# Expert tiles taken block by block instead of chunk by chunk, with results stored at the rows' slots

### What does this kernel compute?

```python
def step(buf, q_i):                        # scan over tokens 64..255
    ki = jnp.concatenate([buf, zeros((B, 1, D))], axis=1)
    alpha = jax.nn.softmax(jnp.einsum('bwd,d->bw', q_i[:, None, :] * ki, w2_w) + w2_b[0], axis=1)
    v_i = jnp.einsum('bwd,bw->bd', ki, alpha)
    return (jnp.concatenate([buf[:, 1:, :], v_i[:, None, :]], axis=1), v_i)
...
h = _layernorm(x) * (1 + ca) + sa
x = x + ga * attention(h)                  # y = tanh(v) * h + h, then a layer norm
h = _layernorm(x) * (1 + cb) + sb
# router: two highest of 8 logits, softmax over the two
# expert e: relu(h @ W1[e] + b1[e]) @ W2[e] + b2[e], W1[e] is 128x512, W2[e] is 512x128
x = x + gb * (gate1 * expert1(h) + gate2 * expert2(h))
```

### What was edited?

A table is now made after every block. It takes as many tiles as are sure to be full by then (1 after the first block of a chunk, 8 after each other block); the partial ones stay for the next block of the chunk, and the last block takes 14 more. The chunks are 4, 4, 3, 4 and 1 blocks, so that there are 163 tiles instead of 170. There are three pairs of DRAM tensors, reused between chunks. A tile's result goes to the same rows as its input had, so the gathers use the scatter's slots; the result tensors (42,624 rows of 512 bytes together) are zeroed at the start by DMAs that ScalarE issues, and the first tile's store waits for them. Inside a scan step the tiles are spread over 14 ticks, with 8 to 12 in a step, from step 0 on; the ReLU is split into two halves at two ticks. The remaining 45 tiles come one per tick from step 12 on, where the epilogue's ticks are closer together. The results of blocks 10 to 15 have buffers of their own, in the tile h_T.

```diff
-CHUNKS = ((0, 3), (3, 3), (6, 3), (9, 3), (12, 3), (15, 1))
+CHUNKS = ((0, 4), (4, 4), (8, 3), (11, 4), (15, 1))
 NCH = len(CHUNKS)
+REGION_OF = (0, 1, 0, 1, 2)
+NREG = 3
 LAST = {blk0 + nb - 1: n for n, (blk0, nb) in enumerate(CHUNKS)}
 CHUNK_OF = {blk: n for n, (blk0, nb) in enumerate(CHUNKS) for blk in range(blk0, blk0 + nb)}
-NT = [2 * G * nb + E - 1 for _, nb in CHUNKS]
-TILE0 = [sum(NT[:n]) for n in range(NCH + 1)]
-NTILES = TILE0[NCH]
-MAXT = max(NT)
+RTILES = [max(G * nb + 1 for n, (_, nb) in enumerate(CHUNKS) if REGION_OF[n] == r) for r in range(NREG)]
+REGION = [128 * k for k in RTILES]
+SPARE = E - 1
+NROWS = [E * rows + 128 * SPARE for rows in REGION]
+QUOTA = [(1 if blk == CHUNKS[CHUNK_OF[blk]][0] else 8) + (14 if blk in LAST else 0) for blk in range(NBLK)]
+TILE0 = [sum(QUOTA[:blk]) for blk in range(NBLK + 1)]
+NTILES = TILE0[NBLK]
+TILE_BLK = [blk for blk in range(NBLK) for _ in range(QUOTA[blk])]
+MAXQ = max(QUOTA)
 MAXJ = max(G * nb for _, nb in CHUNKS)
-REGION = [TOK * nb + 128 for _, nb in CHUNKS]
-DUMMY = 128 * E
-ROW0 = [sum(E * r + DUMMY for r in REGION[:n]) for n in range(NCH + 1)]
-NROWS = ROW0[NCH]
-WORDS = [(nt + 7) // 8 for nt in NT]
-WORD0 = [sum(WORDS[:n]) for n in range(NCH + 1)]
-NWORDS = WORD0[NCH]
+WORDS = [(q + 7) // 8 for q in QUOTA]
+WORD0 = [sum(WORDS[:blk]) for blk in range(NBLK + 1)]
+NWORDS = WORD0[NBLK]
 RING = 8
-LEAD = 5
 WRING = 4
-
 
 
 TICKS = 21
...
-TILE_TICKS = {
-    0: ((1, 2, 10), (2, 2, 10), (3, 2, 11)),
-    1: ((4, 2, 10), (5, 2, 10), (6, 2, 11)),
-    2: ((7, 2, 10), (8, 2, 10), (9, 2, 11)),
-    3: ((10, 2, 14), (11, 2, 14), (12, 2, 3)),
-    4: ((13, 0, 31),),
-    5: ((13, 31, 15),),
-}
-COMBINE = {5: (0, 1), 6: (2,), 8: (3, 4), 9: (5,), 11: (6, 7), 12: (8,), 13: (9, 10, 11, 12, 13, 14)}
-REST = (15,)
-
-TILE_AT = {}
-for _n, _runs in TILE_TICKS.items():
-    _at = [_s * TICKS + _t + _i for _s, _t, _k in _runs for _i in range(_k)]
-    assert len(_at) == NT[_n]
-    for _i, _u in enumerate(_at):
-        assert _u not in TILE_AT
-        TILE_AT[_u] = TILE0[_n] + _i
-TILE_CHUNK = [n for n in range(NCH) for _ in range(NT[n])]
-TAIL_TICKS = max(TILE_AT) - (FINAL + 1) * TICKS + 1
+PER_BLOCK = {0: 9, 1: 8, 2: 11, 3: 12, 4: 8, 5: 8, 6: 11, 7: 12, 8: 8, 9: 11, 10: 12, 11: 8}
+COMBINE = {5: (0, 1), 6: (2, 3), 9: (4, 5), 10: (6, 7), 12: (8, 9, 10), 13: (11, 12, 13, 14, 15)}
+OWN = 10
+
+TICK_OF = [s * TICKS + STEP0 + 14 * k // n for s, n in PER_BLOCK.items() for k in range(n)]
+DENSE0 = len(TICK_OF)
+TICK_OF += [FINAL * TICKS + STEP0 + k for k in range(NTILES - DENSE0)]
+TILE_AT = {u: i for i, u in enumerate(TICK_OF)}
+assert len(TILE_AT) == NTILES and TILE0[14] < DENSE0 + 9
+
+
+def at_stage(sparse, dense):
+
+    return {u + (dense if i >= DENSE0 else sparse): i for u, i in TILE_AT.items()}
+
+
+X_AT = at_stage(1, 1)
+HIDDEN_AT = at_stage(2, 2)
+RELU_A_AT = at_stage(3, 3)
+RELU_B_AT = at_stage(4, 3)
+OUTPUT_AT = at_stage(5, 4)
+DONE_AT = at_stage(6, 5)
+STORE_AT = at_stage(7, 6)
+READY = {0: 0, 1: 0, **{blk: (blk - 2) * TICKS + 14 for blk in range(2, NBLK)}}
+LOAD_AT, WEIGHTS_AT = {}, {}
+for _i, _u in enumerate(TICK_OF):
+    LOAD_AT.setdefault(max(_u - 6, min(_u - 1, READY[TILE_BLK[_i]])), []).append(_i)
+    WEIGHTS_AT.setdefault(max(_u - 2, min(_u - 1, READY[TILE_BLK[_i]])), []).append(_i)
+TAIL_TICKS = max(STORE_AT) - (FINAL + 1) * TICKS + 1
 
 
 def ticks_of(s):
...
+def epilogue_ticks(s):
+
+    return (5, 8, 9, 12) if s == FINAL else (STEP0 + 8, STEP0 + 14, STEP0 + 15, STEP0 + TB)
...
-    xs_dram = nc.dram_tensor("xs_dram", [NROWS, D], F32, kind="Internal").ap()
-    y_dram = nc.dram_tensor("y_dram", [128 * NTILES, D], F32, kind="Internal").ap()
+    xs_dram = [nc.dram_tensor(f"xs_dram{r}", [NROWS[r], D], F32, kind="Internal").ap() for r in range(NREG)]
+    y_dram = [nc.dram_tensor(f"y_dram{r}", [NROWS[r], D], F32, kind="Internal").ap() for r in range(NREG)]
...
+        def results(blk, k, g):
+
+            if blk < OWN:
+                return yc[:, blk % 2, k, g, :]
+            return h_T[:, 1 + 2 * (blk - OWN) + k, D * g:D * (g + 1)]
...
+            def tile_rows(dram, i):
+
+                return dram[REGION_OF[CHUNK_OF[TILE_BLK[i]]]].rearrange("(r p) d -> r p d", p=128)[
+                    bass.ds(words[i] // 8, 1), :, :].rearrange("a p d -> p (a d)")
+
             def load_tile(i):
 
-                n, q = TILE_CHUNK[i], i % RING
-                if i == TILE0[n]:
-                    sp.wait_ge(s_tabs, n + 1)
-                    blocks = CHUNKS[n][0] + CHUNKS[n][1]
+                blk, q = TILE_BLK[i], i % RING
+                if i == TILE0[blk]:
+                    sp.wait_ge(s_tabs, blk + 1)
                     for b in range(2):
-                        sp.wait_ge(s_sc[b], 128 * ((blocks - b + 1) // 2))
-                    sp.wait_ge(s_fill, 16 * NCH + 128 * (n + 1))
+                        sp.wait_ge(s_sc[b], 128 * ((blk + 2 - b) // 2))
+                    if blk in LAST:
+                        sp.wait_ge(s_fill, 16 * NREG + 128 * (LAST[blk] + 1))
                 if i >= RING:
                     sp.wait_ge(s_xTp, i - RING + 1)
-                words[i] = sp.value_load(x_word[0:1, i:i + 1], min_val=0, max_val=8 * (NROWS // 128) - 1)
-                sp.dma_start(xg[:, q, :], xs_dram.rearrange("(r p) d -> r p d", p=128)[
-                    bass.ds(words[i] // 8, 1), :, :].rearrange("a p d -> p (a d)")).then_inc(s_xg[q], 16)
+                words[i] = sp.value_load(x_word[0:1, i:i + 1], min_val=0, max_val=8 * (NROWS[REGION_OF[CHUNK_OF[blk]]] // 128) - 1)
+                sp.dma_start(xg[:, q, :], tile_rows(xs_dram, i)).then_inc(s_xg[q], 16)
 
             def load_weights(i):
                 q = i % WRING
                 if i >= WRING:
                     sp.wait_ge(s_h1, i - WRING + 1 + SEED2)
-                e = words.pop(i) % 8
-                sp.dma_start(w1_cur[:, q, :], W1[bass.ds(e, 1), :, :].rearrange("a d f -> d (a f)")
+                sp.dma_start(w1_cur[:, q, :], W1[bass.ds(words[i] % 8, 1), :, :].rearrange("a d f -> d (a f)")
                              ).then_inc(s_w1c[q], 16)
 
             def store_tile(i):
-                q = i % RING
+                q, n = i % RING, CHUNK_OF[TILE_BLK[i]]
+                if i == 0:
+                    sp.wait_ge(s_yzero, 16 * sum((rows + 2047) // 2048 for rows in NROWS))
+                before = [m for m in range(n) if REGION_OF[m] == REGION_OF[n]]
+                if before and i == TILE0[CHUNKS[n][0]]:
+                    sp.wait_ge(s_cmb, 4 * G * (CHUNKS[before[-1]][0] + CHUNKS[before[-1]][1]))
                 sp.wait_ge(s_yo, i + 1 + SEED2)
-                sp.dma_start(y_dram[128 * i:128 * (i + 1), :], y_out[:, q, :]).then_inc(s_give[q], 16)
-
-            begun = {u - 3: i for u, i in TILE_AT.items() if i in TILE0}
+                sp.dma_start(tile_rows(y_dram, i), y_out[:, q, :]).then_inc(s_give[q], 16)
+                words.pop(i)
...
-                for nxt in COMBINE.get(s + 1, ())[0:2]:
+                for nxt in COMBINE.get(s + 1, ()) if s + 1 <= FINAL else ():
...
+            for r in range(NREG):
+                for row in range(0, NROWS[r], 2048):
+                    k = min(16, (NROWS[r] - row) // 128)
+                    act.dma_start(y_dram[r][row:row + 128 * k, :].rearrange("(k p) d -> p k d", p=128),
+                                  zeros[:, :].unsqueeze(1).to_broadcast([128, k, D])).then_inc(s_yzero, 16)
...
-            def relu(i):
-                e = expert(i)
-                act.wait_ge(s_h1, i + 1 + SEED2)
-                act.wait_ge(s_y, i + 1)
-                for f in range(FC):
+            def relu(i, half):
+                if half == 0:
+                    expert[0] = expert_of(i)
+                    act.wait_ge(s_h1, i + 1 + SEED2)
+                    act.wait_ge(s_y, i + 1)
+                e = expert[0]
+                for f in (0, 1) if half == 0 else (2, 3):
                     m = act.activation(hid[:, i % 2, f, :], ps_h[:, i % 2, 128 * f:128 * (f + 1)], ACT.Relu,
                                        bias=b1_sb[:, e, f:f + 1])
-                m.then_inc(s_hid, 1)
+                if half:
+                    m.then_inc(s_hid, 1)
...
-                    if ended is not None and p % 2 == 0 and p // 2 < N_TAB - 1:
-                        table(ended, p // 2)
-                    if p % 2 and p // 32 < len(comb):
+                    if blk and p % 2 == 0 and p // 2 < N_TAB - 1:
+                        table(blk - 1, p // 2)
+                    if s is not None and s <= FINAL and p % 2 and p // 32 < min(2, len(comb)):
```

More of the change, by code:

```diff
@@ L201, in adaln_block_kernel @@
         tiles_e = sb("tiles_e", [128, E])
-        tiles_to = sb("tiles_to", [128, E])
+        pend = sb("pend", [128, E])
+        upto = sb("upto", [128, E])
+        lim = sb("lim", [128, E + 1])
+        take = sb("take", [128, E])
+        done = sb("done", [128, 2, E + 1])
         delta = sb("delta", [128, E])
```

(120 more changed lines are left out.)

143 lines of the change are left out of this document (66 added, 77 removed).

### What did one profiled run look like?

The page is one execution under the profiler, slowest core; times in us unless marked ns, Lnnn a source line. Parts: engine busy times, 40 slices in busy tenths (PEclk is TensorE's granted clock), DMA queues, the critical chain, the costliest instruction groups (busy, mean ns, idle before and its releaser), DMA issues.

```text
span 1024.3 us, 26663 instructions
## 1 busy us (share of the span) xinstructions
PE 692.6 (68%) x8094; PEld 614.0 (60%) x8094; DVE 653.4 (64%) x3280; ACT 445.0 (43%) x1541; POOL 411.9 (40%) x575
## 2 busy tenths in 40 slices
PE   2227223269697887878796959788797964998860
PEld 2116122158577676767685858667686953898750
DVE  6492555985858686787968586887677675031033
ACT  0332211326363555545372726355564732565440
POOL 6491144722030514533332533351463236742064
PEclk9556655669888888889696979788898996899995
DMA  9940000134141434434343614243463532766552
GB/s 173 141 122 17 0 21 21 38 80 131 38 134 48 127 94 115 115 100 118 80 119 85 169 42 142 67 132 107 111 175 78 137 94 68 218 191 192 152 148 57
DMA packets 116381, 107.39 MB, mean 105 GB/s; under 512 B 15985, under 2 KB 88625, under 8 KB 116242
## 3 DMA queue, kind: packets, MB, share of 16 engines
q1 hardware_dynamic: 104242, 84.30, 33.0%
q0 software_dynamic: 9920, 20.34, 6.7%
q10 hardware_dynamic: 2080, 1.05, 0.3%
HBM read 75.22 MB, written 27.26 MB: 100 GB/s over the span
## 4 chain that ended last, share of the span: by engine, by line
PE 46%; DVE 24%; POOL 7%; SPq 7%; issue 6%; ACT 6%; DMA 3%; ACTq 0%; POOLq 0%; DVEq 0%
PE ps_h L975 14%; PE ps_y L993 10%; PE ps_wide L928 6%; SPq L399 3%; PE ps_y L994 2%; PE ps_wide L950 2%; PE ps_wide L943 2%; POOL yc L630 2%; DVE prod L1439 2%; PE ps_x L968 2%; PE ps_scan L908 2%; POOL x_sb L581 2%; DVE col L1446 2%; ACT hid L757 2%; PE ps_wide L872 1%
## 5 line engine op out<-in xcount | busy, mean ns | idle before, releaser
L975 PE MATMUL ps_h<-x_T,w_cur 128*128 128x128 f32 x1360 | 206.1, 299 | 10.1 <-issue 5.9
L975 PEld LDWEIGHTS ps_h<-x_T,w_cur 128*128 128x128 f32 x1360 | 180.8, 206 | 37.9 <-issue 27.2
L757 ACT ACTIVATE hid<-ps_h,b_sb 128x128 f32<-128x128 f32 x680 | 195.3, 378 | 7.6 <-issue 7.1
L993 PE MATMUL ps_y<-w_sb,hid 128*128 x1360 | 184.2, 279 | 19.0 <-ACT y_out L765 18.3
L993 PEld LDWEIGHTS ps_y<-w_sb,hid 128*128 128x128 f32 x1360 | 166.7, 193 | 24.3 <-issue 24.1
L630 POOL DMA_INDIRECT yc<-y_dram,y_slots x128 | 123.5, 965 | 135.1 <-DMA out_dram<-yc 56.4
L593 POOL TENSOR_TENSOR rstd<-mv,eps_t 128x4 f32<-128x4 f32 x32 | 6.4, 200 | 380.6 <-DVE mv L1164 301.6
L609 POOL DMA_INDIRECT xs_dram<-h_rows,slots x128 | 129.2, 1009 | 46.0 <-issue 43.3
L744 ACT ACTIVATE wgt<-cross 128x1 f32<-128x1 f32 (+3 forms) x192 | 61.9, 322 | 117.7 <-DVE cross L1451 60.3
L1437 DVE SCALAR_TENSOR_TENSOR prod<-wgt,cross 128x1 f32<-128x1 f32 (+3 forms) x192 | 33.1, 172 | 122.0 <-ACT wgt L744 119.5
L968 PE MATMUL ps_x<-ident,xg 128*128 128x128 f32 x170 | 52.0, 306 | 66.6 <-ACT x_T L750 53.1
(11 more groups left out here) (220 smaller groups left out, 1354.7 us busy)
## 6 DMA issues: line engine op xcount, KB each, us to landing
w_cur<-in_L_ffn_W_dram SPq DMA_DIRECT2D x170, 256.0 KB
xg<-xs_dram SPq DMA_DIRECT2D x170, 64.0 KB
y_dram<-y_out SPq DMA_DIRECT2D x170, 64.0 KB
x_sb<-in_L_attn_feature_dram SPq DMA_DIRECT2D x32, 128.0 KB, 10.7
out_dram<-yc SPq DMA_DIRECT2D x64, 64.0 KB
ring_rows<-v_rows SPq DMA_DIRECT2D x48, 64.0 KB
w_sb<-in_L_ffn_W_dram SPq DMA_DIRECT2D x8, 256.0 KB, 4.5
xs_dram<-h_rows,slots POOLq DMA_INDIRECT x128
```

The lines of the kernel that those rows point to most:

```text
L757: m = act.activation(hid[:, i % 2, f, :], ps_h[:, i % 2, 128 * f:128 * (f + 1)], ACT.Relu, bias=b1_sb[:, e, f:f + 1])
L975: m = pe.matmul(ps_h[:, i % 2, 128 * f:128 * (f + 1)], w1_cur[:, i % WRING, 128 * f:128 * (f + 1)], x_T[:, i % 2, :], start=True, stop=True)
L993: pe.matmul(ps_y[:, 0:128], hid[:, i % 2, f, :], w2_sb[:, e, f, :], start=(f == 0), stop=False)
```

### What were the times without the change?

| what | before |
|---|---|
| time, median of 3 runs | 1027.82 us |
| the profiled execution: time | 1026.25 us |
| its span in the profile | 1024.3 us |
| TensorE busy | 692.6 us (68%) |
| VectorE busy | 653.4 us (64%) |
| ScalarE busy | 445.0 us (43%) |
| GpSimd busy | 411.9 us (40%) |
| DMA, mean over the span | 105 GB/s |
| chain that ended last: TensorE, VectorE, GpSimd, SyncE's queue | 46%, 24%, 7%, 7% |
| ScalarE's first instruction after its start-up waits | at 103.95 us |
| last instruction of GpSimd's fill for the chunk that ends with block 14 | at 864.52 us |

### What was expected?

It took the scan to be bound by a VectorE/ScalarE row chain with TensorE tiles squeezed in: 1028 - 35 (tail) + 28 (zeroing) - 20 (spacing) + 13 (tables) - 3 (tiles) = about 1011 us. Predicted 1010 us, 8 in 10 between 972 and 1048 us.

### Faster or slower?

Slower: a run takes 6.9% more time than it did.

The change makes the kernel slower: 1099.33 us (median of 4 runs, 1097.93 to 1105.47 us) against 1027.51 us for the kernel before beside it. The ratio is 1.0695, with a 95% interval of 1.067 to 1.072. The forecast was 1010 us, with a range of 972 to 1048 us.

What follows compares the result with a forecast made beforehand.

Steps and rivals of the forecast that it cites:

- a gain of 10 us: Scan steps: spacing the tiles -20 us, tables at every block +13 us, fewer tiles -3 us.
- a gain of 35 us: Tail: last tile of block 14's chunk stored near 926 us, then 40 gathers in 50 us; called the firm gain.
- the sentence on how the kernel could end slower: Start: zeroing also blocks ScalarE's issue and first scatters, prologue some 70 us late, spacing gives nothing; about 1060 us; slower: 0.28.
- the term of 28 us: Start: zeroing 21.8 MB at 173 GB/s lasts until 230 us; first tile store and SyncE's later transfers wait, 25 to 30 us.
- Spreading the tiles and splitting the ReLU: Scan steps: tiles over 14 ticks and a halved ReLU let ScalarE answer the row chain sooner; 20 us over twelve steps.
- the tables at every block: Scan: some 130 more small VectorE operations, half of them on the row chain; a loss of about 13 us.
- the lower number of tiles: Scan steps: 118 tiles replace 121, at about 1 us each; a gain of 3 us.

### Why was the prediction wrong?

The forecast was 1010 us, and the kernel took 1099.33 us. The main cause of the slowdown is the zeroing of the new result tensors, 21.8 MB, whose DMAs ScalarE issues at the start. It holds ScalarE for 57.13 us, so that the scan starts 43.8 us late; with the same zeroing issued by SyncE, whose queue is free then, the kernel took 1063.18 us, 36.2 us less. The second cause is a buffer: two blocks are gathered at a time in scan steps 5 and 9, and the second waits for the store of an earlier block, with the next step's norm behind it in GpSimd's order. With buffers of their own for these blocks the kernel took 1076.96 us, 22.4 us less. With both edits it took 1041.95 us, 1.0098 times the kernel before. The gains add up (57.4 us measured, 58.6 us as a sum), and make four fifths of the 71.8 us.

What made the kernel slow and what made the forecast wrong are not the same list. At the start, with the zeroing, the forecast had a loss of 28 us, and the first scan step began 43.8 us late; in the scan it had a gain of 10 us, and it was a loss of 41.4 us; in the tail a gain of 35 us, and it was 12.3 us. Of the 89 us between forecast and measurement about 16 us are from the start, 51 us from the scan and 23 us from the tail.

Point by point:

- **Zeroing, forecast as a loss of 25 to 30 us: right in sign, wrong in mechanism and size.** The forecast took 173 GB/s, the rate of the loads at the start, had the zeroing last until 230 us, and let SyncE's first tile store wait for it. The trace shows 346 and 347 GB/s, so that the data had landed before the first tile came; nothing waited for it there. What it cost was the issue. That ScalarE might be held was in the forecast, but only in the sentence on how the kernel could end slower, which named 1060 us; in the sum it stood at nothing. The step that failed was to treat a DMA's issue as free for the engine that issues it: a megabyte in rows of 512 bytes held ScalarE for about 3 us. That the term of 28 us has the sign and the order of the loss is luck, since the wait that it stood for did not occur. The Trainium skill, page "Perfetto Trace Analysis", section "What 'DMA-bound' means", tells two cases apart: the DMA engines are what binds, or the issuing engine's track is solid with DMA slices, and then it is the making of descriptors; for both it says that large descriptors are what matters. Here both signs stood together. The issues were solid on ScalarE, and the DMA engines were full at 347 GB/s in the same 60 us, with one issue for each megabyte landed (3.0 us). The advice held in part: with stretches of 8 KB instead of 512 bytes ScalarE was held for 30.5 us instead of 59.9 us, and the kernel took 1071.22 us. It was not freed; the first transfers took 0.4 us to issue and the later ones 1.6 us. The same page, section "DMA Optimizations", says that balancing DMAs over the engines that can issue them may help where the making of descriptors binds. No run balanced them. Moving all of them to SyncE did not make the issue shorter (65.12 us), but SyncE had nothing else to issue then, and the scan started only 5.9 us later than in the kernel before.

- **The wait for a buffer: not seen.** The forecast said of the gathers only that those of the tail have buffers of their own. The table that places the blocks went from (0, 1), (2,) to (0, 1), (2, 3), and the store of block 1 stands at the end of the step in SyncE's order. That could have been read from the kernel and the diff. It made the norm 15.7 us late in step 5 and 17.1 us late in step 9, and with buffers of their own for blocks 3 and 7 the kernel was 22.4 us faster. In the forecast this wait stood at nothing.

- **Spreading the tiles and splitting the ReLU, forecast as a gain of 20 us: the size was right, for the pair.** With the zeroing on SyncE and the two blocks' own buffers in place, dense tiles with a whole ReLU took 1061.2 us and spread tiles with a halved one 1041.95 us. The parts can't be taken one by one: dense tiles with a halved ReLU took 1105.43 us. The pair shortens the row chain by 35.5 us and lengthens the serial stretch between two steps by 16.2 us, since the last tiles run on into it. The forecast did not see that cost; its mechanism, that ScalarE answers the row chain sooner, fits the 35.5 us, and that the net comes to 19 us, near its 20 us, is in part luck.

- **The scan without that pair: mis-sized.** With the zeroing on SyncE, the own buffers, tiles as dense as before and a whole ReLU the scan still took 699.1 us, where the kernel before had 658.3 us. The forecast had the tables at every block cost 13 us and the lower number of tiles give 3 us back, +10 us in sum; +40.8 us were measured. 10.7 us of that are in the row chain of step 0, which had no tiles before (40.2 against 29.5 us). VectorE ran 161 instructions more than before in the whole kernel and was busy 9.1 us longer, so its busy time alone does not make the other 30 us. How they divide over the tables at every block, the later loads of weights, and the order of the combines was not tested.

- **The tail, forecast as a gain of 35 us: right in sign, 12.3 us in size.** The 40 gathers took 50 us as forecast, and dense tiles follow each other every 2.12 us (1003.93 to 1006.05 us). But the gathers began too late: at 1039.23 us, which is 954.1 us on the clock of the kernel before (less the 85.1 us by which step 12 begins later), not 926 us. The 22 tiles that had to be done before took 56.9 us from the first copy of an output to the last (967.75 to 1024.64 us), 2.71 us each, not 2.12 us, which makes 12 us. And the first gather came 14.6 us after that last copy (1024.64 to 1039.23 us). SyncE's timeline shows both:

```profile
974.84 0.37 SPq L484 DMA_DIRECT2D y_dram<-y_out  x1
975.26 2.65 SPq L441 DMA_DIRECT2D out_dram<-yc  x4
979.50 0.35 SPq L467 DMA_DIRECT2D xg<-xs_dram  x1
...
1001.42 0.34 SPq L467 DMA_DIRECT2D xg<-xs_dram  x1
1001.98 0.33 SPq L473 DMA_DIRECT2D w_cur<-in_L_ffn_W_dram  x1
1002.41 0.37 SPq L484 DMA_DIRECT2D y_dram<-y_out  x1
1003.59 0.34 SPq L467 DMA_DIRECT2D xg<-xs_dram  x1
...
1023.02 6.81 SPq L467 DMA_DIRECT2D xg<-xs_dram  x6
...
1035.39 1.07 SPq L484 DMA_DIRECT2D y_dram<-y_out  x1
```

  For each tile SyncE needs 2.17 us (1001.42 to 1003.59 us), as much as TensorE, and three times the store of a finished block (2.65 us and the gap behind it) comes between. The result copied at 1024.64 us is stored only at 1035.39 us, 10.8 us later, because six loads for the last block and the stores of earlier tiles stand before it in SyncE's order; the gathers wait for that store. The forecast said that the stores no longer hold up the loads; they did, and the loads held up the stores. This is read from the order of the rows and was not tried.

What stays open: the kernel with both edits is still 12.5 us slower than the one before. In the traced executions that is 15.7 us, a later start (3.7 us) and a longer scan (23.0 us) less a shorter tail (10.9 us). 20.0 us of the longer scan lie in the serial stretches between two steps; for one of them the trace shows output matmuls of late tiles standing there for 3.3 us, and the rest was not followed up.

### What carries over to other kernels?

Count the issue of a DMA as work of the engine that issues it, and in a row of large transfers with short rows price it at the time in which the DMA engines move them. Give bulk transfers to an engine whose order is empty at that time, and write long stretches instead of short rows. Where an engine's order is fixed, put nothing that can wait for a buffer ahead of work that the main chain needs, and check this against where the buffer's store stands in its own engine's order. Don't take apart stages that were tuned together: halving the ReLU cost 44 us with dense tiles, while the pair of spread tiles and a halved ReLU was 19 us faster than dense tiles and a whole one. And price each stage by itself before adding up: here terms for the start, the scan and the tail were all too favourable, by 16, 51 and 23 us.

### What did the runs show of the hardware?

The zeroing moved 346 and 347 GB/s in rows of 512 bytes from SBUF to DRAM, twice the 173 GB/s that the kernel before moved in its first slice, which loads rows and has the DMA engines busy for 90% or more too; with stretches of 8 KB it reached 426 GB/s. A megabyte in rows of 512 bytes took about 3 us to issue on ScalarE (57.13 us for 19) and 3.1 us on SyncE (65.12 us for 21), as long as it took to move; the very first issue took 0.4 us. With 8 KB stretches the first took 0.37 us and, once several were queued, the later ones 1.6 us each, while the time from issue to landing rose from 9.1 to 18.0 us. With 21.8 MB moved by SyncE in the background of the start, the first scan step began 5.9 us later than in the kernel before, of which 3.7 us were there before the transfer began.
